# One fixed region per expert in the sorted rows, with 28 of 32 tiles routed at the end of the attention stage

## Chip, core and metric

One core of a Trainium2 chip runs the whole kernel as one launch. The metric is the device time in microseconds (us), from the first to the last instruction and what lies around them; lower is better.

## What is computed

A gated cross-attention block on 4096 tokens of 256 channels, and behind it a mixture of experts. The reference, cut to what matters here:

```
x = x + tanh(g_xattn) * attention(layernorm(x), ctx)       # 16 heads of 128, 4 KV heads
xf = layernorm(x)
probs = softmax(xf @ gate_w.T)                             # 8 experts
top_p, top_i = top_k(probs, 2)
y = sum over the 2 experts e of top_p * (silu(xf @ fc1[e].T) * (xf @ fc2[e].T)) @ proj[e].T
shared = silu(xf @ shared_fc1.T) * (xf @ shared_fc2.T) @ shared_proj.T
x = x + tanh(g_ffn) * (y + sigmoid(xf @ shared_gate_w.T) * shared)
```

An expert is 176 wide and the shared path 704 wide. Products are made of float32 values that are split in a high and a low part (`w_h`, `w_l`), with three matmuls for each product (`three_products`, L60 to L64).

## The kernel before

**Order of the work.** Two blocks of instructions follow each other. `attention_pass` takes the 32 tiles of 128 tokens, one step for each, with two more steps to drain: step t projects tile t, makes softmax, weighted values and output of tile t-1, and the router's logits of tile t-2 (`logits`). `ffn_pass` is then, on TensorE: a preparation that turns and splits the shared weights (`prep`, 9 pieces); `BEFORE` = 4 groups of 512 tokens through the shared path (`group(n)`); 36 pairs of 128-row blocks through the experts (`pair_steps`); 4 more shared groups; a tail on VectorE and the output queue. Each engine has its own program, written out in order, and semaphores tie them together.

**A shared group** has 6 chunks (`SH_CHUNKS`). For chunk c TensorE runs `up(n, c)` (12 matmuls of 512 columns), then `down(n, c - 2)` (12 of 256 columns). ScalarE makes the SiLU and the high part, VectorE the product `hid` and the low part: in VectorE's `group` the order within a chunk is product (L1557), `low` of the chunk ahead (L1524), then `routing(n, c)` in group 0. `down(n, c)` waits for `low(n, c)`. The experts' weights are turned beside groups 2 and 3 (`beside`, `turn_expert`, L1704 and L1711).

**Routing.** The two best experts of each token are found by compares on 128 x 256 values (`find`, `choose`, `without_first`), between the pieces of the preparation on VectorE. Group 0 then counts hits per tile with two matmuls (`count_hits`), adds up the tiles (`add_tiles`), counts each expert's blocks of 128 rows (`count_blocks`), from that the row at which each expert starts (`start_rows`), and each token's two rows (`places`, `place_of`, `slots`). Every routing instruction waits for the one ahead (`link`). GpSimd then writes each tile's rows to `sorted_x` by two indirect transfers per tile (L1264), from row buffers that SyncE fills (`load_rows`, L1170). The sorted rows are packed, so block b starts at row 128 b. SyncE loads a pair of blocks by one transfer (L1197) and stores its results to `sorted_y` by one (L1214). GpSimd gathers each tile's two result rows (L1272), and VectorE adds them with their gain (`add_picked`, L1539). GpSimd also clears unused rows of the experts' weights (L1257) at the start of `ffn_pass`. `sorted_x` is cleared during attention, 288 rows a step (L302).

**The end.** Result rows are added for group n itself in chunks 4 and 5 and for an older group in chunks 1 and 2. With 4 groups before and 4 behind the experts, the last older group is added after the last chunk: `add_picked(BEFORE - 1, ...)` on both sides of `close`.

Of the kernel before, what the change touches and what calls it, by code (L numbers as in the profile page):

```python
# [48 lines left out]
RAW_CHUNKS = 4  # L49
GROUP = 512  # L50
# [15 lines left out]

def attention_pass(nc, ins, kept, scratch):
# [7 lines left out]
    ZP = 96  # L75
    ZC = sorted_x.shape[0] * C // (T * ZP)

    with ExitStack() as es:
# [50 lines left out]
        zeros = sb("zeros", [ZP, ZC])  # L129
# [43 lines left out]
        zeros_ready = sem("zeros_ready")  # L173
        raw_fc_in, cleared, x1_out, x2_out = kept["raw_fc_in"], kept["cleared"], kept["x1_out"], kept["x2_out"]
# [3 lines left out]
        stage = es.enter_context(nc.sbuf_tensor("stage", [P, QF], F32))  # L178
# [70 lines left out]
        def _(sp):  # L249
# [36 lines left out]
            def step(k, p, t):  # L286
# [30 lines left out]
            sp.wait_ge(zeros_ready, 1)  # L317
            turns(step)(sp)

        @block.gpsimd  # L320
        def _(pool):
# [7 lines left out]
            pool.wait_ge(pool_consts, 3)  # L329
# [198 lines left out]
        def _(dve):  # L528
# [122 lines left out]

            def step(k, p, t):
                pk, pp = at(k, p, -1)
                nk, np_ = at(k, p, 1)
                first, second = (isinstance(t, int) and t == n for n in (0, 1))
                if first:
                    first_projections()
                if has(t, 0) and not first:
# [9 lines left out]
                if second:  # L668
                    split_low(WO_FIRST)
                if has(t, 0) and not first:  # L670
                    add_bias(t, 2)
                if has(t, -1):
# [3 lines left out]
                if has(t, 0) and not first:  # L676
                    add_bias(t, 3)
                for u in range(2):
# [16 lines left out]
                for u in range(2):  # L695
# [4 lines left out]
                    if has(t, -1):  # L700
                        heads = slice(u * Q8, u * Q8 + Q8)
                        for b in range(2):
# [4 lines left out]
                                              ot_h[:, heads, own], ALU.subtract).then_inc(o_split, 1)  # L707
                if has(t, 0):
# [35 lines left out]
        def _(pe):  # L744
# [104 lines left out]
            def step(k, p, t):  # L849
                pk, pp = at(k, p, -1)  # L850
                nk, np_ = at(k, p, 1)
                first, second = (isinstance(t, int) and t == n for n in (0, 1))
                for j in FIRST_ORDER if first else range(6):
# [57 lines left out]
def ffn_pass(nc, ins, kept, scratch, out):  # L911
# [3 lines left out]
    x2_dram, sorted_x, sorted_y, part_dram = scratch["x2"], scratch["sorted_x"], scratch["sorted_y"], scratch["part"]  # L915
    out_tok = out.rearrange("b s c -> (b s) c")
    ident, logits, tanh_g = kept["ident"], kept["logits"], kept["tanh_g"]
    NB = sorted_x.shape[0] // P
# [5 lines left out]
    BEFORE = NG - 4  # L924
    PAIRS = NB // 2
    LAG = 6
    BELOW_ALL = 1e30
    PE_PAIRS = 6

    with ExitStack() as es:  # L930
# [24 lines left out]
        small = [P, T, NE]  # L955
# [904 lines left out]
```

## Time and profile before

| | |
|---|---|
| median of 3 runs | 1128.99 us (1128.9 to 1131.96) |
| the profiled execution, its own time | 1127.39 us |
| its span, first to last instruction | 1125.7 us |
| TensorE busy in the span | 1081.6 us, 96% |
| VectorE, ScalarE, GpSimd busy | 829.9, 680.3, 687.4 us |
| read from and written to HBM | 62.76 and 50.33 MB |

A busy TensorE isn't TensorE at its peak. A row of the timeline gives start and duration in us, the engine, the line, the operation, output from inputs, and in brackets the idle time ahead of it and who ended it. "PEclk" is the granted share of TensorE's 2.4 GHz. "SPq" is a transfer issued on SyncE's queue. Names of tiles are given without their numbers.

### The profile page before, as it was taken

How to read it: one execution, taken by the hardware profiler on the slowest of the kernel's cores; microseconds unless marked ns; L12 is line 12 of the kernel's file. 1: busy time of each engine (PE TensorE's matmuls, PEld its weight loads, DVE VectorE, ACT ScalarE, POOL GpSimd, SP SyncE). 2: the span in 40 equal slices, each digit the busy share in tenths (PEclk: the TensorE clock that was granted, in tenths of full speed). 3: DMA queues.
4: the chain of work that ended last, by engine and by line, in shares of the span. 5: the costliest groups of instructions: out<-in, count | busy, mean ns of one | idle time of the engine just before them, and what ended most of it. 6: DMA issues, size and time to landing. Idle time of an engine off the chain costs nothing. (4 is left out here: it accounts for less than half of the span.)

```text
span 1125.7 us, 27463 instructions
## 1 busy us (share of the span) xinstructions
PE 1081.6 (96%) x8498; PEld 956.2 (85%) x8499; DVE 829.9 (74%) x1725; ACT 680.3 (60%) x2327; POOL 687.4 (61%) x881
## 2 busy tenths in 40 slices
PE   4899999999999999999999999878999999999997
PEld 3798888889888888888888889767887899998886
DVE  6878878887888788888878887746554666653767
ACT  4767776777677667767775776632344455554322
POOL 4777877777778777777787787731776000003775
PEclk9899999999999999999999999968999999999999
DMA  8111221121112111211211121035677344445664
GB/s 280 58 45 49 63 64 48 43 79 45 48 43 82 44 48 56 68 47 44 65 59 48 43 84 60 25 125 170 210 259 245 122 132 130 135 135 173 211 208 147
DMA packets 104113, 113.72 MB, mean 101 GB/s; under 512 B 10234, under 2 KB 90499, under 8 KB 104067
## 3 DMA queue, kind: packets, MB, share of 16 engines
q1 hardware_dynamic: 90626, 87.89, 24.6%
q0 software_dynamic: 6144, 16.79, 4.5%
q10 hardware_dynamic: 7296, 8.46, 2.4%
q8 instruction: 26, 0.43, 0.1%
q14 instruction: 21, 0.16, 0.0%
HBM read 62.76 MB, written 50.33 MB: 100 GB/s over the span
## 5 line engine op out<-in xcount | busy, mean ns | idle before, releaser
L416 ACT ACTIVATE sq_junk<-qk 128x128 bf16<-128x128 f32 x640 | 188.9, 298 | 52.8 <-DVE qk L577 52.8
L1272 POOL DMA_INDIRECT ex_all<-sorted_y,slot x64 | 67.0, 1046 | 176.7 <-DMA sorted_y<-raw_p 157.5
L361 POOL TENSOR_TENSOR rnorm<-meansq,neg_half 128x4 f32<-128x4 f32 x160 | 161.8, 1011 | 12.5
L62 PE MATMUL yb<-wo_h,ot_h 128*128 128x256 f32 x512 | 155.1, 303 | 0.0
L64 PE MATMUL yb<-wo_h,ot_l 128*128 128x256 f32 x512 | 144.6, 282 | 0.0
L63 PE MATMUL yb<-wo_l,ot_h 128*128 128x256 f32 x512 | 144.3, 282 | 0.0
L366 POOL TENSOR_TENSOR qk<-qk,rnorm 128x512 f32<-128x512 f32 x128 | 135.6, 1060 | 10.1
L562 DVE TENSOR_TENSOR qt_l<-turn,qt_h 128x512 f16<-128x512 f32 x128 | 85.6, 689 | 63.4 <-ACT qt_h L519 63.1
L416 ACT ACTIVATION_READ_ACCUMULATOR sq_junk<-qk 128x1 f32 x640 | 121.1, 189 | 0.0
L577 DVE TENSOR_TENSOR qk<-work,bias 128x512 f32<-128x512 f32 x160 | 106.0, 679 | 15.6 <-PE work L64 15.6
L343 POOL TENSOR_TENSOR probs<-probs,row_max 128x512 f32<-128x512 f32 x64 | 67.0, 1047 | 82.6 <-DVE row_max L601 82.6
L62 PE MATMUL work<-wq_h,xc_h 128*128 128x512 f32 x256 | 104.2, 407 | 3.6 <-DVE wq_l L538 3.6
L431 ACT ACTIVATE probs<-probs 128x512 f32<-128x512 f32 x64 | 40.0, 626 | 109.6 <-POOL probs L343 109.6
L350 POOL TENSOR_TENSOR probs<-probs,row_inv 128x512 f32<-128x512 f32 x64 | 69.0, 1078 | 55.4 <-DVE row_inv L586 55.3
L63 PE MATMUL work<-wq_l,xc_h 128*128 128x512 f32 x256 | 101.1, 395 | 0.0
L64 PE MATMUL work<-wq_h,xc_l 128*128 128x512 f32 x256 | 101.0, 395 | 0.0
L780 PE MATMUL turn<-ident,qk 128*128 128x128 f32 x640 | 96.8, 282 | 3.3 <-DVE xc_l L557 2.0
L62 PEld LDWEIGHTS yb<-wo_h,ot_h 128*128 128x128 f32 x512 | 97.5, 190 | 0.8 <-issue 0.5
L63 PEld LDWEIGHTS yb<-wo_l,ot_h 128*128 128x128 f32 x512 | 97.7, 191 | 0.0
L64 PEld LDWEIGHTS yb<-wo_h,ot_l 128*128 128x128 f32 x512 | 97.1, 190 | 0.0
L1305 ACT ACTIVATE act_s<-ps 128x512 f32<-128x512 f32 (+1 forms) x48 | 28.7, 598 | 109.6 <-PE ps L64 109.5
L519 ACT ACTIVATE qt_h<-turn 128x512 f16<-128x512 f32 x128 | 73.1, 595 | 36.0 <-PE turn L780 35.9
(221 smaller groups left out, 3450.0 us busy)
## 6 DMA issues: line engine op xcount, KB each, us to landing
sorted_x<-zeros SPq DMA_DIRECT2D x32, 288.0 KB, 2.7
raw_p<-sorted_x SPq DMA_DIRECT2D x36, 256.0 KB, 2.7
sorted_y<-raw_p SPq DMA_DIRECT2D x36, 256.0 KB, 2.2
xt<-in_x_dram SPq DMA_DIRECT2D x32, 128.0 KB, 2.1
ct<-in_ctx_dram SPq DMA_DIRECT2D x32, 128.0 KB, 2.2
xr<-in_x_dram SPq DMA_DIRECT2D x32, 128.0 KB, 2.0
x_scratch<-x SPq DMA_DIRECT2D x32, 128.0 KB, 1.7
x_scratch<-xn SPq DMA_DIRECT2D x32, 128.0 KB, 1.8
```

What stands on the lines that cost most here:

```text
L62: eng.matmul(out, stat_hi, mov_hi, start=first, stop=False)
L63: eng.matmul(out, stat_hi, mov_lo, start=False, stop=False)
L64: return eng.matmul(out, stat_lo, mov_hi, start=False, stop=last)
L343: pool.tensor_tensor(probs[:, heads, :], probs[:, heads, :], row_max[:, heads].unsqueeze(2).broadcast_to([P, Q8, SEQ]), ALU.subtract).then ...
L350: pool.tensor_tensor(probs[:, heads, :], probs[:, heads, :], row_inv[:, heads].unsqueeze(2).broadcast_to([P, Q8, SEQ]), ALU.mult).then_inc ...
L361: pool.tensor_tensor(rnorm[:, s], meansq[:, s], neg_half[:, s], ALU.pow).then_inc(rn_ready, 1)
L366: pool.tensor_tensor(part, part, rnorm[:, s].unsqueeze(2).broadcast_to([P, 4, HD]), ALU.mult).then_inc(normed, 1)
L416: ins_ = act.activation(sq_junk[:, col:col + HD], qk[:, col:col + HD], ACT.Square, scale=1.0 / QK_GAIN, accum_out=sumsq[:, 4 * j + h:4 * j ...
L519: act.activation(qt_h[:, :, 4 * j:4 * j + 4, :], turn[:, 1 - j % 2, :].rearrange("p (h b n) -> p b h n", h=4, b=2), ACT.Copy).then_inc(qk_ ...
L562: dve.tensor_tensor(qt_l[:, :, 4 * j:4 * j + 4, :], turn[:, 1 - j % 2, :].rearrange("p (h b n) -> p b h n", h=4, b=2), qt_h[:, :, 4 * j:4 ...
L577: dve.tensor_tensor(dst, work[:, bank_of[j], :], bias[:, col:col + BANK], ALU.add).then_inc(proj_taken, 1)
L780: ins_ = pe.transpose(turn[:, bank, i * P:i * P + P], qk[:, col + i * HD:col + (i + 1) * HD], ident[:, :])
```

## The change

- `sorted_x` becomes 8 regions of 4096 rows and 128 rows behind them (9216 rows before, 32896 now). Each step of attention clears 128 rows of each region, 1 MB by one transfer of 1 KB pieces; results go back into `sorted_x` in place of `sorted_y`.
- An expert's rows start at e x 4096, so a token's row doesn't need the counts of later tiles. The best experts of tiles 0 to 27 are found in VectorE's attention step 31 (`early_picks`, 14 linked instructions), TensorE counts them at the start of step 32, and their rows are made in step 32 (`early_slots`, 14 linked). Tiles 28 to 31 are done in `ffn_pass`, on 128 x 32 values (`late_picks`, `late_rows`).
- SyncE loads the first four row tiles ahead of group 0's tokens, and GpSimd starts to write rows without waiting for `slots_ready`, up to tile 27.
- A block's start row comes from a table (`rows`, made by `rows_of_blocks`), read into SyncE's registers by one instruction for every two pairs. Each pair is loaded and stored by 2 + 2 transfers of 128 rows instead of 1 + 1 of 256.
- `BEFORE` is 3, with 5 groups behind the experts. The experts' weights are turned beside groups 1 and 2. Older groups are added in chunks 2 and 3 of groups 4, 5 and 6; none is left for the end.
- GpSimd's four memsets of 2048 columns (`ep_h`, `ep_l`) go to VectorE, `routing(0, 3)`. ScalarE's two Exp of the routing go behind chunk 4 of group 0, which takes one table load for Exp and one back to SiLU.

```diff
@@ attention_pass, SyncE @@
-                    sp.dma_start(sorted_x[bass.ds(t * (ZP * ZC // C), ZP * ZC // C), :].rearrange(
-                        "(p a) c -> p (a c)", p=ZP), zeros[:, :]).then_inc(cleared, 16)
+                    sp.dma_start(sorted_x[0:NE * N, :].rearrange("(e r) c -> r e c", e=NE)[bass.ds(t * P, P), :, :],
+                                 zeros[:, :].unsqueeze(1).broadcast_to([P, NE, C])).then_inc(cleared, 16)
@@ attention_pass, VectorE @@
+            def early_slots():
+
+                dve.wait_ge(early_counted, 1)
+                mine = slice(T // 2, T // 2 + EARLY)
+                link(dve.tensor_copy(before[0][:, mine, :], own))
+                reach, i = 1, 0
+                while reach < T:
+                    link(dve.tensor_tensor(before[1 - i][:, mine, :], before[i][:, mine, :],
+                                           before[i][:, T // 2 - reach:T // 2 - reach + EARLY, :], ALU.add))
+                    reach, i = reach * 2, 1 - i
+                slots.places(dve, before[1][:, mine, :])
+                for s in range(2):
+                    slots.place_of(dve, s)
+                link(slots.rows(dve))
...
@@ ffn_pass @@
-    BEFORE = NG - 4
+    BEFORE = NG - 5
+    EARLY = T - LATE
...
-        beside = {(2 + m // 2 // SH_CHUNKS, m // 2 % SH_CHUNKS): (m, m + 1) for m in range(0, len(ex_prep), 2)}
+        beside = {(1 + m // 2 // SH_CHUNKS, m // 2 % SH_CHUNKS): (m, m + 1) for m in range(0, len(ex_prep), 2)}
...
@@ ffn_pass, SyncE @@
             attention_stored(sp)
+            for t in range(XR):
+                load_rows(t)
             load_tokens(sp, 0)
             load_job(sp, 0)
...
+            def load_row_numbers(k, m):
+                more = min(2 * LAG + 2, LAG + NB - 2 * m) if isinstance(m, int) else 2 * LAG + 2
+                row[0] = nc.values_load_multi_w_load_instructions(
+                    rows[0:1, bass.ds(k * 4, more)], engines=[mybir.EngineType.SP], min_val=0, max_val=NE * T * P,
+                    skip_runtime_bounds_check_because="at most the first row behind the last region")[1]
+
+            def load_pair(at_, half):
+
+                for b in range(2):
+                    sp.dma_start(xb[:, half, b, :], sorted_x[bass.ds(row[0][at_ + b], P), :]).then_inc(xb_in[half], 16)
@@ ffn_pass, GpSimd @@
-            pool.wait_ge(slots_ready, 1)
-
             for t in range(T):
+                if t == EARLY:
+                    pool.wait_ge(slots_ready, 1)
@@ ffn_pass, VectorE @@
                 elif (n, c) == (0, 3):
-                    place_of(0, pick1)
-                    slots()
+                    experts_of_blocks()
+                    for low_high in (ep_h, ep_l):
+                        for r0, r1 in ((32, 64), (64, P)):
+                            dve.memset(low_high[r0:r1, 1, :].bitcast(F32), 0.0).then_inc(zeroed, 1)
                 elif (n, c) == (0, 4):
+                    rows_of_blocks()
+                elif (n, c) == (0, 5):
                     shared_gates()
-                    experts_of_blocks()
-                elif (n, c) == (0, 5):
                     gains()
...
-                if n == NG - 1:
-                    add_picked(BEFORE - 1, (0, 1))
                 if n != BEFORE - 1:
                     close(n, j)
-                if n == NG - 1:
-                    add_picked(BEFORE - 1, (2, 3))
```

**VectorE, start of attention step 31**, before (`qk` is tile 31's projection with its bias, `row_sum` tile 30's softmax sums):

```order
L593 SCALAR_TENSOR_TENSOR probs<-work,w_small,mask 128x512 [waits p_turned,s_done]
L601 TENSOR_REDUCE row_max<-probs 128x8 [waits s_taken]
L577 TENSOR_TENSOR qk<-work,bias 128x512 [waits qk_turned,proj_done]
L577 TENSOR_TENSOR qk<-work,bias 128x512 [waits proj_done]
L664 TENSOR_SCALAR xn<-x,moments,rstd 128x256 [waits x2_turned,x2_rstd]
L583 TENSOR_REDUCE row_sum<-probs 128x8 [waits expd]
L586 RECIPROCAL row_inv<-row_sum 128x8 [waits probs_ready,summed]
L577 TENSOR_TENSOR qk<-work,bias 128x512 [waits proj_done]
L583 TENSOR_REDUCE row_sum<-probs 128x8 [waits expd]
```

and in the change:

```order
L760 MEMSET stage 128x128 [waits raw_l]
L760 MEMSET stage 128x128 [waits early_route]
L98 TENSOR_REDUCE cols<-logits 128x28 [waits lg_taken,pool_consts,early_route]
L102 TENSOR_TENSOR stage<-logits,cols 128x224 [waits early_route]
L103 TENSOR_TENSOR stage<-stage,rank 128x224 [waits early_route]
L664 TENSOR_TENSOR qk<-work,bias 128x512 [waits qk_turned,proj_done,early_route]
L664 TENSOR_TENSOR qk<-work,bias 128x512 [waits proj_done]
L805 TENSOR_SCALAR xn<-x,moments,rstd 128x256 [waits x2_turned,x2_rstd]
L670 TENSOR_REDUCE row_sum<-probs 128x8 [waits expd]
L673 RECIPROCAL row_inv<-row_sum 128x8 [waits probs_ready,summed]
L106 TENSOR_REDUCE cols<-stage 128x28
L107 TENSOR_TENSOR stage<-stage,cols 128x224 [waits early_route]
```

Five linked instructions stand ahead of the first bias add, two ahead of the third; two more stand ahead of the second row sum, two ahead of the fifth bias add, and three ahead of `kt_l`.

**VectorE, group 0, chunks 3 and 4** (`hid` is the chunk's product, `hid_l` the low part of the chunk before it), before:

```order
L1557 TENSOR_TENSOR hid<-ps,act_s 128x512 [waits silu_done,hid_low,h2_done,route]
L1524 TENSOR_TENSOR hid_l<-hid,hid_h 128x512 [waits hid_high]
L1484 TENSOR_TENSOR work<-pick,place 128x256
L1485 TENSOR_REDUCE slot_f<-work 128x32 [waits route]
L1484 TENSOR_TENSOR work<-pick,place 128x256 [waits route]
L1485 TENSOR_REDUCE slot_f<-work 128x32 [waits route]
L1489 CAST slot<-slot_f 128x64 [waits route]
L1557 TENSOR_TENSOR hid<-ps,act_s 128x512 [waits hid_low,silu_done,h2_done]
L1524 TENSOR_TENSOR hid_l<-hid,hid_h 128x512 [waits hid_high]
```

and in the change (`ex_all` holds the experts' weights):

```order
L1692 TENSOR_TENSOR hid<-ps,act_s 128x512 [waits silu_done,hid_low,h2_done,route]
L1661 TENSOR_TENSOR hid_l<-hid,hid_h 128x512 [waits hid_high]
L1621 TENSOR_TENSOR stage<-block_no,blocks 128x504
L1623 TENSOR_REDUCE expert_f<-stage 128x72 [waits route]
L1624 CAST expert<-expert_f 128x72 [waits route]
L1650 MEMSET ex_all 32x2048
L1650 MEMSET ex_all 64x2048
L1650 MEMSET ex_all 32x2048
L1650 MEMSET ex_all 64x2048
L1692 TENSOR_TENSOR hid<-ps,act_s 128x512 [waits hid_low,silu_done,h2_done]
L1661 TENSOR_TENSOR hid_l<-hid,hid_h 128x512 [waits hid_high]
L1628 TENSOR_TENSOR stage<-stage,n_blocks 128x504
```

The four memsets stand between chunk 3's product and its low part, where four instructions of 256 columns and a cast stood.

## Rows read from the trace of the kernel before

**Rows 1.** Windows by stage: start:end, length, busy us by engine (instructions), granted clock, DMA share, GB/s.

```profile
24.00:706.00 682.00, 676.10 (x5899) 593.95 (x5899) 564.23 (x1102) 486.90 (x1889) 518.65 (x698) 0.99 0.18 57
706.00:764.40 58.40, 42.97 (x311) 36.47 (x309) 37.55 (x91) 28.09 (x90) 28.29 (x35) 0.78 0.28 90
764.40:814.80 50.40, 50.34 (x265) 43.30 (x265) 29.12 (x63) 14.55 (x25) 21.97 (x22) 0.95 0.58 184
814.80:877.20 62.40, 62.30 (x353) 49.49 (x351) 30.75 (x62) 27.94 (x62) 41.34 (x43) 1.00 0.71 235
877.20:1022.50 145.30, 142.99 (x1078) 141.53 (x1078) 88.35 (x258) 82.72 (x178) 0.00 (x0) 1.00 0.43 136
1022.50:1118.30 95.80, 95.00 (x560) 83.66 (x560) 59.90 (x119) 29.88 (x52) 66.96 (x64) 1.00 0.60 190
```

**Rows 2.** VectorE's timeline, steps 31 and 32.

```profile
709.39 0.67 DVE L583 TENSOR_REDUCE row_sum<-probs 128x8 f32<-128x512 f32 x1
...
738.36 1.29 DVE L705 TENSOR_TENSOR ot_l<-work,ot_h 128x512 fp32r<-128x512 f32 x2 [1.24 <-ACT ot_h L490]
744.32 0.48 DVE L727 SCALAR_TENSOR_TENSOR x<-yb,tanh_g,xr 128x256 f32<-128x256 f32 x1 [4.67 <-PE yb L64]
```

**Rows 3.** GpSimd's timeline, step 31.

```profile
710.38 1.05 POOL L350 TENSOR_TENSOR probs<-probs,row_inv 128x512 f32<-128x512 f32 x1 [0.34 <-DVE row_inv L586]
...
722.10 1.28 POOL L393 TENSOR_TENSOR v_own<-v,v_own 128x512 fp32r<-128x512 f32 x1
```

**Rows 4.** TensorE's timeline, first turn of step 32.

```profile
728.77 0.55 PE L861 MATMUL yb<-ident,xn 128*128 128x128 f32 x2 [2.86 <-DVE xn L664]
```

**Rows 5.** Windows of TensorE's clock, columns as in rows 1.

```profile
728.00:730.00 2.00, 0.55 (x2) 0.20 (x2) 1.51 (x4) 0.35 (x1) 1.52 (x2) 0.74 0.00 0
...
768.00:770.00 2.00, 2.00 (x6) 1.57 (x5) 0.02 (x1) 0.02 (x1) 0.00 (x0) 0.52 1.16 336
```

**Rows 6.** VectorE's timeline, routing between the preparation's pieces.

```profile
756.12 0.41 DVE L1391 TENSOR_REDUCE col_place<-work 128x32 f32<-128x256 f32 x1
756.56 0.42 DVE L1392 TENSOR_TENSOR pick<-work,col_place 128x256 f32<-128x256 f32 x1
```

**Rows 7.** TensorE's timeline, group 0's first matmul.

```profile
764.46 0.79 PE L62 MATMUL ps<-xg_h,w_h 128*128 128x512 f32 x1 [2.54 <-DVE wp_l L1419]
```

**Rows 8.** DMA issues 753 to 757: KB each, us to landing.

```profile
xg_l<-x2l_scratch SPq DMA_DIRECT2D x1, 512.0 KB, 5.9
```

**Rows 9.** Groups by form: count, busy us, mean ns of one, idle before.

```profile
L1305 ACT ACT_TABLE_LOAD x1 | 1.3, 1283 | 0.0
...
L603 DVE MEMSET zeros<- 96x768 f32 x1 | 0.7, 698 | 1.0 <-PEq L1848 1.0
```

**Rows 10.** VectorE's timeline, group 0.

```profile
780.99 0.69 DVE L1557 TENSOR_TENSOR hid<-ps,act_s 128x512 f32<-128x512 f32 x1
...
787.03 0.68 DVE L1493 TENSOR_TENSOR work<-block_no,blocks 128x504 f32<-128x504 f32 x1
```

**Rows 11.** TensorE's timeline, `down(0, 3)` begins.

```profile
787.37 0.28 PE L1683 MATMUL ps<-wp_h,hid_h 128*128 128x256 f32 x1
```

**Rows 12.** Waits of SyncE's queue and TensorE: total us, times, longest.

```profile
SPq L1214 <- ACT raw_p L1348: 93.0, 36, 3.8
...
PE ps L1753 <- DMA raw_p<-sorted_x: 1.4, 1, 1.4
```

**Rows 13.** SyncE's queue, one issue of a pair's load.

```profile
897.19 0.39 SPq L1197 DMA_DIRECT2D raw_p<-sorted_x  x1
```

**Rows 14.** GpSimd's timeline, last of 64 writes, last of 64 gathers.

```profile
872.06 0.96 POOL L1264 DMA_INDIRECT sorted_x<-xrow,slot  x1 [0.30 <-issue]
...
1115.71 0.94 POOL L1272 DMA_INDIRECT ex_all<-sorted_y,slot  x1 [0.30 <-issue]
```

**Rows 15.** VectorE's timeline, the tail.

```profile
1116.47 3.25 DVE L1539 SCALAR_TENSOR_TENSOR raw_fc<-ex_all,gain,raw_fc 128x256 f32<-128x256 f32 x8
...
1121.33 1.66 DVE L1539 SCALAR_TENSOR_TENSOR raw_fc<-ex_all,gain,raw_fc 128x256 f32<-128x256 f32 x4
```

More of the change, by code:

```diff
@@ L64, in three_products, with routing_views @@
     return eng.matmul(out, stat_lo, mov_hi, start=False, stop=last)
+COLS = ("top1", "top2", "sum", "inv", "second", "place", "sig", "sinv")
+def routing_views(stage, T):
+    views, at_ = {}, 0
+    for name, n in (("pick1", T), ("pick2", T), ("place", T), ("hit", T), ("left", T),
+                    ("before0", T // 2 + T), ("before1", T // 2 + T)):
+        views[name] = stage[:, at_:at_ + n * NE].rearrange("p (t e) -> p t e", e=NE)
+        at_ += n * NE
+    views["of_block"] = stage[:, 3 * T * NE:5 * T * NE]
+    return views
@@ L650, in first_projections, with link, early_picks @@
                 x_lows(1)
+            chain = 0
+            def link(ins_):
+                nonlocal chain
+                chain += 1
+                ins_.then_inc(early_route, 1)
+                dve.wait_ge(early_route, chain)
+            early = slice(0, EARLY)
+            picks = Picks(kept, early, link)
+            own, under = (work[:, 4, i * T * NE:i * T * NE + EARLY * NE].rearrange("p (t e) -> p t e", e=NE)
+                          for i in range(2))
+            slots = Slots(kept, early, own, under, link)
+            before = [kept["routing"][f"before{i}"] for i in range(2)]
+            def early_picks(part):
+                if part == 0:
+                    dve.wait_ge(raw_l, len(pieces))
+                    for b in before:
+                        link(dve.memset(b[:, 0:T // 2, :], 0.0))
+                    dve.wait_ge(pool_consts, 5 + 2 * NE)
+                    dve.wait_ge(lg_taken, EARLY)
+                    picks.first(dve)
+                elif part == 1:
+                    picks.choose(dve, picks.pick1)
+                elif part == 2:
+                    picks.without_first(dve)
+                elif part == 3:
+                    picks.second(dve)
+                elif part == 4:
+                    picks.choose(dve, picks.pick2)
+                elif part == 5:
+                    link(picks.both(dve))
+                    assert chain == EARLY_HITS
+            def early_slots():
[11 more added lines that the diff above has]
+                link(slots.rows(dve))
             def step(k, p, t):
@@ L654, in step @@
                 nk, np_ = at(k, p, 1)
-                first, second = (isinstance(t, int) and t == n for n in (0, 1))
+                first, second, last = (isinstance(t, int) and t == n for n in (0, 1, T - 1))
                 if first:
                     first_projections()
+                if last:
+                    early_picks(0)
                 if has(t, 0) and not first:
@@ L707, in step @@
                                               ot_h[:, heads, own], ALU.subtract).then_inc(o_split, 1)
+                if last:
+                    early_picks(4)
+                    early_picks(5)
+                if isinstance(t, int) and t == T:
+                    early_slots()
                 if has(t, 0):
@@ L1189, in _ @@
             load_job(sp, 1)
[L1190 removed]
+            for t in range(XR + 2, T):
                 load_rows(t)
@@ L1226, in _ @@
                 load_job(sp, j)
-            for j in range(BEFORE, last - 1):
+            for j in range(BEFORE, last):
                 n = jobs[j][0]
```

304 lines of the change are left out of this document (173 added, 131 removed).

## Prediction

> **What bounds the kernel now.** I read the windows by stage first: they show where TensorE isn't full, because only there can a change of order gain. It is full from 764.4 to 1118.3 us, busy 350.6 of 353.9 us over four windows, and half idle at the turn from attention to the shared path: 42.97 of 58.4 us from 706 to 764.4, at a mean clock of 0.78 [rows 1]. Behind 1118.3 only VectorE and the output queue work, for 7.4 us (the span ends at 1125.7). The matmuls of the whole kernel stay the same (two small counting matmuls more), so the sum is made of what happens in three places: the end of attention with the preparation, the new order within group 0, and the tail. Then come the timelines of single engines there, and the waits.
>
> **GpSimd's transfers.** They are what the change works on. The 64 writes end at 873.0, 4 us ahead of the pair stage, and the 64 gathers at 1116.7, where the last shared group ends [rows 14]. Both fit, with nothing to spare. Moving the writes forward by some 30 us makes 3 groups enough ahead of the pairs: two groups with experts' turns beside them take 62.4 us, two others 50.4 [rows 1], so the pairs would start 87.6 us behind the first group's start, and 56 writes of 0.96 us with 0.30 between them [rows 14], 71 us from near 761, are through by 835. Five groups behind last some 120 us (four take 95.8), the gathers 64 times 0.94 and 0.30, 80 us. But none of these waits stands in TensorE's list today; what TensorE waits for at the pairs is 1.4 us of a load [rows 12]. Room was gained where little was lost; the gain that is left is at the tail.
>
> **Attention step 31, +3.6 us.** VectorE gets 14 linked instructions: two short memsets (0.2 each) and 12 of 224 columns. Of 256 columns one takes 0.42 and the next starts 0.44 behind it [rows 6]; for 224 I take 0.42, so 5.4 us in all. Five stand ahead of the first bias add: 1.6 us. Four more, 1.7 us, stand ahead of the second row sum (at 709.39 now [rows 2]), so it comes 3.3 us late. It releases GpSimd's multiply at 710.38, and GpSimd is then busy without a gap to 723.4 [rows 3]: its norms feed the turns of tile 31's queries, whose scores open the softmax that ends the stage. GpSimd has no slack, so 3.3 us go through, and VectorE's last three instructions (1.3 us, ahead of `kt_l`) add some 0.3. Bounds: 0, if TensorE's and VectorE's own slack took it all, and 5.4, if every instruction counted.
>
> **Step 32, +1.0 us.** `early_slots` stands where VectorE waits 4.67 us for the output projection: free at 739.65, needed at 744.32 [rows 2]. 13 instructions at 0.42 and a cast of 0.2 are 5.7 us, 1.0 more than the gap. Bounds 0 and 1.5. The counting matmuls lie in TensorE's 2.86 us of idle time at the start of that step [rows 4].
>
> **Preparation, -0.5 us.** Ten of VectorE's routing instructions leave the gaps between its pieces, 4.4 us at 0.44 [rows 6], and eleven of 32 columns come. VectorE's last piece is what releases group 0's first matmul at 764.46 [rows 7]. But TensorE's transposes there run at half clock, and the tokens of group 0, which land 5.9 us after their issue [rows 8], now go out behind four row loads, some 1.8 us of issue (0.39 and a gap each, [rows 13]) and 0.5 MB. I take 3 us later, near where the shorter preparation would end. Bounds: 4.4 gained, 1.5 lost.
>
> **Group 0, +7.7 us: the largest term.** Four memsets of 2048 columns stood on an idle GpSimd. They now stand on VectorE between the product of chunk 3 and its low part, which `down(0, 3)` waits for. The one VectorE memset of length took 698 ns for 768 columns [rows 9], so 2048 take 1.86, four 7.4. From the product at 780.99 [rows 10]: product and low part 1.2, two instructions of 504 columns at 0.7 (0.68 and its gap, [rows 10]) and a cast 1.6, memsets 7.4, product and low part of the next 1.25, which is 792.4. `down(0, 3)` begins at 787.37 now [rows 11]: TensorE has run out of other work (its next `up` is done too) and waits 5.0 us. In step 32 the clock fell after an idle 2.86 us: the granted clock of 728 to 730 is 0.74, half of it at 1.2 GHz [rows 4, 5]. It came back close to 770 (0.52 from 768 to 770), 5.5 us after group 0 began [rows 5, 7]. So I expect a fall here too, and 5.5 us at half speed lose 2.7. That is long enough to hide the second thing, `rows_of_blocks` with the gates behind it (5 us of VectorE) and ScalarE's two table loads, 1.28 us each [rows 9]. Bounds: 0.8, if a memset went twice as fast, and 9, if the low part of chunk 5 were waited for as well.
>
> The Trainium skill, "VectorE: DVE Perf Modes", section "Zero memsets can be issued as uint32 (trn2)", says that a memset takes one cycle per element whatever its type; at the 0.96 GHz of the same page an estimate for 2048 columns is 2.13 us, and the sum would be 1.1 us higher. The row has 698 ns for 768 columns, under the 800 of that rule.
>
> **Start of the pairs, +0.9 us.** The first pair now needs a register read and two issues. A second issue is some 0.45 us [rows 13]; the register read has no row on SyncE; I take as much again. Bounds 0.4 and 3. In the loop SyncE waits 93.0 us in 36 pairs for results, 2.6 a pair [rows 12], and the new load and store issues take 0.9 of it: nothing. A load has two pairs' time to land. If the cover were gone, each us over it would cost 36.
>
> **Clearing 32 MB more, 0.** Attention's DMA engines are busy 0.18 of the time from 24 to 706 us, at 57 GB/s [rows 1]; 1 MB more in each of its 31 steps of 22 us is under 50 GB/s. No engine waits for it, and SyncE's wait for space would only delay loads that have a step in hand.
>
> **Tail, -2.9 us.** Eight adds stand ahead of `close` and four behind it [rows 15]; four stay. `close` could begin at 1118.1, but TensorE's last matmul ends at 1118.3, the end of the last window [rows 1]: 1118.4 instead of 1119.75, and the 1.6 us of the last four go.
>
> **Sum.** 3.6 + 1.0 - 0.5 + 7.7 + 0.9 - 2.9 = +9.8. Against the profiled execution's 1127.39 that is 1137.2. The median of the runs shown is 1.6 us higher, so the median becomes 1138.8. A measurement of this kernel can tell about 0.3%, 3.4 us, from no change: faster is below 1125.6, slower above 1132.4.
>
> **Rivals.**
> 1. *The new work is absorbed.* VectorE is busy 37.55 of 58.4 us from 706 to 764.4 [rows 1], and takes the picks in its idle time (+0.8); the clock doesn't fall in group 0 (+5.0). With the other terms 1129.0 + 0.8 + 1.0 - 0.5 + 5.0 + 0.5 - 2.9 = 1132. For it: TensorE's 1.4 us of idle time at 877 left the clock at 1.00 [rows 1, 12]. Against it: GpSimd's chain without a gap. 0.17, two thirds of it in the band.
> 2. *The preparation was the price (faster).* If VectorE's pieces alone set the time to 764.46, and the tokens land early enough, 4.4 us are gained there. It decides if memsets are short too (TensorE waits under 1 us at `down(0, 3)`) and the picks are absorbed: 1129.0 + 0.8 - 4.4 + 0.8 + 0.4 - 2.9 = 1124. For it: TensorE's 2.54 us of wait for VectorE [rows 7]. 0.13.
> 3. *SyncE becomes the bound of the pairs.* A register read of more than 3.4 us per two pairs (twice 2.6 less 0.9, [rows 12, 13]) would do it; each us more costs 18: about 1157 at 1 us. 0.06.
> 4. *Clearing costs attention*, 0.5 us in each of 32 steps: 1155. Against it: 0.18 of DMA. 0.05.
> 5. *It doesn't do what it says*: the early picks don't let the writes begin early, since the row loads come late, and the terms cancel: 1129. 0.07.
>
> The forecast has 0.52. Slower: 0.50 of it, rivals 3 and 4, and part of 1: 0.67. Faster: rival 2, 0.13. The rest, 0.20, is the same. The range goes from 1127, inside the band below rival 1, to 1148, the forecast with its terms at their upper ends; it leaves out most of rival 2 and rivals 3 and 4.
>
> **What would show it.** In the changed profile: TensorE's largest single wait behind the preparation at `down(0, 3)`, released by VectorE's `hid_l`, near 5 us, four VectorE memsets near 1.86 us ahead of it, and the granted clock at 0.5 for some us behind; row sums of step 31 3 us late against their bias adds, and attention's end 4 to 5 us later; first matmul of group 0 near 768.5; writes over by 840, and no wait for them; pairs at 3.96 us; last `close` without adds around it. The forecast is wrong if the wait in group 0 is under 3 us, or if a pair takes longer.

## The result and the profile after

The changed kernel takes **1147.9 us** (median of 4 runs, 1146.5 to 1148.24), the kernel before 1128.95 beside it (1128.57 to 1131.96): ratio 1.016, 95% interval 1.014 to 1.0179. It is slower, as forecast (1138.8, range 1127 to 1148), but by 19.0 us where the sum had 9.8. The median lies 0.1 us inside the upper end of the range. The profiled execution took 1146.5 us, with a span of 1144.7 against 1125.7.

The windows by stage, cut where the stages now end (columns as in [rows 1]: start:end, length, busy us by engine with instructions, granted clock, DMA share, GB/s):

```profile
24.00:705.30 681.30, 674.97 (x5893) 593.22 (x5892) 564.36 (x1102) 485.71 (x1883) 515.30 (x696) 0.99 0.29 93
705.30:769.70 64.40, 45.73 (x312) 39.49 (x311) 45.04 (x109) 28.04 (x88) 25.43 (x33) 0.76 0.26 76
769.70:797.70 28.00, 21.78 (x106) 18.15 (x106) 18.23 (x36) 9.35 (x15) 13.99 (x15) 0.93 0.75 255
797.70:803.70 6.00, 5.95 (x20) 5.27 (x21) 5.56 (x16) 1.11 (x3) 4.77 (x5) 0.51 0.43 145
803.70:871.80 68.10, 64.08 (x357) 50.54 (x356) 33.99 (x69) 28.66 (x64) 39.79 (x41) 1.00 0.66 214
871.80:876.00 4.20, 4.14 (x23) 4.14 (x24) 0.69 (x1) 0.65 (x2) 0.00 (x0) 0.59 0.36 99
876.00:1022.50 146.50, 145.84 (x1084) 144.38 (x1083) 87.22 (x255) 82.62 (x178) 0.00 (x0) 1.00 0.42 132
1022.50:1140.40 117.90, 117.11 (x669) 102.02 (x667) 71.73 (x140) 35.63 (x61) 64.46 (x64) 1.00 0.53 165
```

The turn takes 64.4 us where it took 58.4 [rows 1]. Two new stretches run at half the clock, 797.7 to 803.7 (0.51) and 871.8 to 876.0 (0.59), and TensorE was idle ahead of both. TensorE's waits from 700 us on (total us, times, longest):

```profile
PE yb L1020 <- DVE xn L805: 7.1, 3, 2.9
PE ps L1813 <- DVE hid_l L1661: 7.0, 2, 6.2
PE ps L1883 <- DMA raw_p<-sorted_x: 4.0, 1, 4.0
PE turn L974 <- POOL probs L437: 2.9, 3, 1.6
PE ps L64 <- DMA xg_l<-x2l_scratch: 2.4, 1, 2.4
PE ps L1766 <- DMA raw_fc<-in_L_ffn_shared_fc_dram: 2.4, 1, 2.4
```

The second is `down(0, 3)` with 6.25 us (the other 0.75 stand in the last group, as 0.80 do in the kernel before), the third the start of the pairs (1.4 in [rows 12]), the fifth the first matmul of group 0, which now waits for its tokens and not for VectorE [rows 7]. The last is a wait of the preparation for shared weights, which the kernel before doesn't have. VectorE in front of `down(0, 3)` (start, length, engine and line, operation; in brackets the idle time before it):

```profile
787.20 0.20 DVE L1624 CAST expert<-expert_f 128x72 int32<-128x72 f32 x1
787.88 1.76 DVE L1650 MEMSET ex_all<- 32x2048 f32 x1 [0.48 <-issue]
790.12 1.76 DVE L1650 MEMSET ex_all<- 64x2048 f32 x1 [0.48 <-issue]
792.37 1.76 DVE L1650 MEMSET ex_all<- 32x2048 f32 x1 [0.48 <-issue]
794.62 1.76 DVE L1650 MEMSET ex_all<- 64x2048 f32 x1 [0.48 <-issue]
796.41 0.69 DVE L1692 TENSOR_TENSOR hid<-ps,act_s 128x512 f32<-128x512 f32 x1
797.02 0.68 DVE L1661 TENSOR_TENSOR hid_l<-hid,hid_h 128x512 fp32r<-128x512 f32 x1
```

One memset is busy 1.76 us, but the next starts 2.25 us behind it: four take 9.0 us with the idle time ahead of each, and the wait ends with `hid_l`, at 797.75.

**Attention step 31.** VectorE's bias adds come behind the picks, and some of its linked instructions are much longer than their kind:

```profile
707.16 1.29 DVE L664 TENSOR_TENSOR qk<-work,bias 128x512 f32<-128x512 f32 x2
...
709.52 0.33 DVE L106 TENSOR_REDUCE cols<-stage 128x28 f32<-128x224 f32 x1
709.89 1.08 DVE L107 TENSOR_TENSOR stage<-stage,cols 128x224 f32<-128x224 f32 x1
...
712.45 0.69 DVE L670 TENSOR_REDUCE row_sum<-probs 128x8 f32<-128x512 f32 x1
...
713.85 0.90 DVE L102 TENSOR_TENSOR stage<-stage,cols 128x224 f32<-128x224 f32 x1
...
722.02 0.39 DVE L107 TENSOR_TENSOR stage<-stage,cols 128x224 f32<-128x224 f32 x1
722.44 0.39 DVE L117 TENSOR_TENSOR stage<-stage 128x224 f32<-128x224 f32 x1
...
729.39 0.69 DVE L688 TENSOR_REDUCE row_max<-probs 128x8 f32<-128x512 f32 x1
...
749.92 0.48 DVE L879 SCALAR_TENSOR_TENSOR x<-yb,tanh_g,xr 128x256 f32<-128x256 f32 x1
```

GpSimd in the same stretch:

```profile
709.68 1.04 POOL L437 TENSOR_TENSOR probs<-probs,row_inv 128x512 f32<-128x512 f32 x1 [3.23 <-DVE row_inv L673]
713.46 1.04 POOL L437 TENSOR_TENSOR probs<-probs,row_inv 128x512 f32<-128x512 f32 x1 [2.73 <-DVE row_inv L673]
...
725.61 1.28 POOL L480 TENSOR_TENSOR v_own<-v,v_own 128x512 fp32r<-128x512 f32 x1
```

L107 takes 0.39 us at 722.02 and 1.08 where GpSimd's multiply of 512 columns runs beside it (709.68 to 710.72), L102 0.90 beside the next multiply. The Trainium skill, "SBUF — State Buffer", section "Who interferes with whom", says that a VectorE instruction with two inputs in SBUF contends with a GpSimd instruction that reads SBUF. The trace agrees for these multiplies; beside GpSimd's work on 4 columns (from 722.12 on) L117 keeps its 0.39 us. GpSimd's second multiply is 3.1 us later than in [rows 3], its last operation 3.5 us, and the softmax of tile 31 with it: `row_max` starts 4.25 us later than before (725.14 there). The step had begun 1.2 us earlier than before, so it costs 5.5 us. (The lead is there from the first tiles on, and it isn't the change's. Executions differ there: the first tile's `x` stands at 60.3 to 62.1 us in the four traces with the attention of the kernel before, and at 59.9 to 63.5 in the ten with that of the change. From there to the `x` of tile 29 it is 642.4 to 642.6 and 642.1 to 642.4 us.)

**The clock in step 31.** Before the change TensorE is busy all through this step, at a granted clock of 1.00:

```profile
703.93:725.75 21.82, 21.79 (x197) 19.16 (x193) 16.83 (x33) 15.41 (x61) 16.18 (x21) 1.00 0.10 32
```

In the changed kernel it is idle for 1.7, 0.7 and 1.3 us between 706.7 and 716.6, and behind that the clock is at its lower level (0.51) for 3 us, from 718.7 to 721.7. The kernel of experiment 1 has the same instructions here, and there the lower level lasts 6 us. The same window, first in the changed kernel, then in `memsets_gpsimd`:

```profile
717.40:723.40 6.00, 6.00 (x45) 5.62 (x42) 4.81 (x10) 4.72 (x16) 5.69 (x8) 0.72 0.30 90
```

```profile
717.40:723.40 6.00, 6.00 (x35) 5.52 (x34) 4.33 (x9) 4.60 (x15) 5.64 (x8) 0.50 0.29 90
```

VectorE's rows agree within 0.1 us up to 717.4; behind the longer stretch `row_max` comes 1.45 us later in its step. So the lower clock goes through to the softmax. Of the six traces with this attention two have the short stretch, and take 47.2 us from the `x` of tile 29 to that of tile 31; four have the long one, and take 49.0 or 49.1. The kernel before takes 40.4. The end of attention thus costs 6.8 us in the profiled execution, which was the shortest of its four, and 8.6 in others; what decides between the two stays open.

**GpSimd's writes.** The forecast had the first 56 through by 835 and all over by 840. The 56th ends at 847.8, the last at 860.1:

```profile
780.29 0.96 POOL L1426 DMA_INDIRECT sorted_x<-xrow,slot  x1 [0.30 <-issue]
788.87 0.96 POOL L1426 DMA_INDIRECT sorted_x<-xrow,slot  x1 [7.62 <-DMA xrow<-x_scratch]
...
859.10 0.96 POOL L1426 DMA_INDIRECT sorted_x<-xrow,slot  x1 [0.30 <-issue]
```

They start at 764.0, and wait 22.1 us in all for loads of rows: 6.7 ahead of the first, 7.6 at tile 6, whose load stands in SyncE's queue behind the experts' weights and the tokens of group 1.

**Every matmul behind the preparation is a little longer.** This is a plain group behind the pairs, before (1050.9 on) and after (1071.3 on), each with all its matmuls and a clock of 1.00 throughout:

```profile
1050.90:1073.90 23.00, 23.00 (x137) 20.23 (x136) 15.89 (x32) 7.03 (x12) 17.82 (x18) 1.00 0.73 230
```

```profile
1071.30:1094.80 23.50, 23.50 (x136) 20.51 (x135) 15.93 (x32) 7.03 (x12) 18.02 (x19) 1.00 0.77 234
```

The first matmuls of successive groups stand 22.95 us apart before and 23.55 after. Nobody waits: 43 pitches of each 512-column matmul average 0.2293 us before and 0.2334 after, those of 256 columns 0.1151 and 0.1199. The last group, beside which no gather runs (DMA share 0.07), is as slow. Nothing in the diff touches these matmuls, but it moved the tiles of the second stage in SBUF.

**The tail** ends as forecast. TensorE's last matmul ends at 1140.36, and four adds follow it:

```profile
1138.43 1.67 DVE L1674 SCALAR_TENSOR_TENSOR xy<-ex_all,gain,xy 128x256 f32<-128x256 f32 x4
1140.50 1.66 DVE L1719 SCALAR_TENSOR_TENSOR xy<-ps,sgate,xy 128x256 f32<-128x256 f32 x4 [0.40 <-PE ps L1815]
```

The account of the 19.0 us, by the two traces: start of attention -1.2 (a difference of the two executions, see above), step 31 +5.5, step 32 +1.3, preparation -0.3 (group 0 begins at 769.73); from there to the pairs +10.9; pairs +3.0; groups behind +2.8 (five times 0.55); tail -3.0. For the +10.9 there are 6.25 at `down(0, 3)`, 2.6 more of wait at the pairs, up to 1.6 in three groups of slower matmuls, and the clock (2.9 lost behind the wait, 1.1 less than before at the start of group 0): 12.2, so 1.3 of it overlaps or is put too high. The +3.0 of the pairs are 1.7 at half clock and some 1.3 of slower matmuls: the median pair takes 4.00 us and not 3.96, and 4.00 too in `before_shifted` (experiment 5), where only the tiles are moved.

### The profile page after: what moved, and what is told of

The parts are those of the page before. It is cut to its first block and busy times, and to the rows that moved or that the text cites. A ratio compares the mean times of both kernels' runs of the same rounds, so it can differ in the third digit from the quotient of the medians.

```text
span 1144.7 us, 27765 instructions
## 1 busy us (share of the span) xinstructions
PE 1092.5 (95%) x8502; PEld 966.2 (84%) x8503; DVE 844.2 (74%) x1751; ACT 683.0 (60%) x2329; POOL 676.1 (59%) x893
## 3 DMA queue, kind: packets, MB, share of 16 engines
HBM read 62.24 MB, written 74.06 MB: 119 GB/s over the span
## 5 line engine op out<-in xcount | busy, mean ns | idle before, releaser
L1434 POOL DMA_INDIRECT ex_all<-sorted_x,slot x64 | 64.5, 1007 | 186.8 <-issue 186.8
```

## Experiments

Each edit is made to the changed kernel unless it says otherwise. Ratios are against runs of the kernel before on the same chip (1128.2 to 1128.5 us); the changed kernel has 1.016.

**1. The four long memsets back on GpSimd, ahead of its writes** (`memsets_gpsimd`).

```diff
 # GpSimd, ahead of its writes
+            step_ = 2
+            for low_high in (ep_h, ep_l):
+                for r0, r1 in ((32, 64), (64, P)):
+                    pool.wait_ge(consts_made, step_)
+                    pool.memset(low_high[r0:r1, 1, :].bitcast(F32), 0.0).then_inc(consts_made, 1)
+                    step_ += 1
...
 # VectorE, routing(0, 3)
-                    for low_high in (ep_h, ep_l):
-                        for r0, r1 in ((32, 64), (64, P)):
-                            dve.memset(low_high[r0:r1, 1, :].bitcast(F32), 0.0).then_inc(zeroed, 1)
```

> The changed kernel with one edit: the four memsets of 2048 columns stand on GpSimd again, ahead of its scatters, on their own count. Theory (memsets on VectorE are the price of group 0): the wait of 6.25 us at down(0, 3) falls to under 1 us, the clock doesn't fall behind it, and group 0 ends 8 to 9 us earlier: 1139.4 us against 1147.9. Rival (the wait is the rest of the routing or the clock): it falls by less than half, and the time is over 1144. The scatters begin 7 us later and still end ahead of 862, so the pairs don't wait for them.

1144.85 us, ratio 1.0143 (1.0126 to 1.016). The theory of the wait held: TensorE waits nowhere within group 0 (the 0.7 us below stand in the last group), and from its first matmul to where it comes to the pairs it takes 89.2 us instead of 98.2. Its time didn't: 3 us came of 8 to 9. TensorE's waits:

```profile
PE ps L1886 <- DMA raw_p<-sorted_x: 9.0, 1, 9.0
PE ps L1816 <- DVE hid_l L1664: 0.7, 1, 0.7
```

TensorE now waits 9.0 us for the pairs' first load, 5.0 more than in the changed kernel. I had written that the writes would end ahead of 862 without harm. They ended at 863.7, and experiment 7 shows that such a late end bounds the pairs. This execution also had the long stretch at the lower clock in step 31.

**2. The same memsets in GpSimd's gap at tile 6** (`memsets_in_stall`): the loop above stands inside `for t in range(T)`, under `if t == 6`.

> The changed kernel with the four long memsets on GpSimd, but between the scatters of tiles 5 and 6, where it stood idle for 7.6 to 8.6 us waiting for a load of rows. Theory (the edit that put them ahead of all scatters took the 6.25 us out of group 0 and lost most of it at the pairs, whose first load waited for a last scatter that had moved from 860.1 to 863.7): the wait at down(0, 3) is under 1 us, the last scatter ends within 1 us of where it ends in the changed kernel, TensorE waits 4 to 6 us at the pairs, and the time is 1140 us, against 1144.9 with the memsets ahead and 1147.9 without the edit. Rival (the pairs' start is set by something else, so that all that group 0 gains is lost there): the wait at the pairs is over 8 us and the time over 1144.

1144.84 us, ratio 1.0138 (1.0121 to 1.0155): the rival's time, with a wait at the pairs of 7.8 us, just short of its 8. The last write ended at 862.6, 2.6 us later than in the changed kernel and not within 1. From group 0 to the pairs TensorE took 89.2 us again. So of the 9 us gained there 5.0 and 3.8 are lost at the pairs in the two kernels, wherever GpSimd does the memsets.

**3. The early picks in VectorE's waits** (`picks_in_gaps`).

```diff
-                if last:
-                    early_picks(0)
...
                     q_low(t, 0)
...
+                    if last:
+                        early_picks(0)
                     q_low(t, 1)
+                    if last:
+                        early_picks(1)
                     q_low(t, 2)
```

Parts 2 to 5 stand likewise in step 32: ahead of the second row sum, of the two `pt_l` and of `ot_l`; the counting matmuls stand ahead of the output projection.

> The changed kernel with the early picks moved: parts 0 and 1 stand in step 31 at VectorE's two waits for the queries' high parts, parts 2 to 5 in step 32 at its waits, and the counting matmuls behind the weighted values of step 32. Theory (what costs in step 31 is the place ahead of the bias adds and row sums): row_max of tile 31 comes some 5 us earlier, step 32 gives back up to 1 us, and the time is 1143 us against 1147.9. Rival (14 more instructions cost their 5.9 us wherever they stand, as the stage has no slack): the last x1 of attention stands where it stood, within 1 us, and the time is over 1147.

1142.84 us, ratio 1.0132 (1.0115 to 1.0149), as the theory had it. From the `x` of tile 29 to that of tile 31 it takes 43.3 us; 40.4 before, 47.2 or 49.0 after. The picks and the slots together cost 6.8 us or more in one place and 2.9 in another. In step 31 TensorE has work again, and the clock stays up:

```profile
702.20:725.00 22.80, 21.91 (x195) 19.09 (x192) 19.79 (x39) 15.49 (x61) 16.51 (x21) 1.00 0.10 31
```

**4. The row numbers read earlier** (`numbers_early`).

```diff
             sp.wait_ge(experts_ready, 2)
+            load_row_numbers(0, 0)
             sp.wait_ge(ex_turned, len(ex_prep))
-            load_row_numbers(0, 0)
```

> The changed kernel with SyncE's first read of the row numbers moved ahead of its wait for the last turn of the experts' weights. Theory (TensorE's 3.97 us at the start of the pairs are the read on SyncE between the release and the first load): the first load goes out 2 us earlier, the wait is near 2 us, and with less time at half clock behind it the kernel takes 1145 us against 1147.9. Rival (it is the landing of the loads, now two for a pair): the wait stays over 3.5 us and the time within 1 us of 1147.9.

1147.65 us, ratio 1.0165 (1.0148 to 1.0182): no gain that can be seen, as its four times lie 3 us apart in two pairs (1145.8 and 1146.5, 1148.8 twice). The first load went out 0.2 us behind the last turn instead of 2.0, so the read is worth 1.8 us there. But from that load to the first matmul it took 4.4 us where it had taken 3.4, and the wait was 3.2 where it had been 4.0. One issue on SyncE took 1.89 us there, 1.03 at most in the changed kernel, and 0.35 as a rule; what lengthens it stays open. Neither theory covers this.

**5. Addresses.** Five kernels with nothing but unused tiles added. `align_w` tries the address modulo 64:

```diff
+        pad_w = sb("pad_w", [P, 8])
         w12_h, w12_l = sb("w12_h", [P, SH_CHUNKS, 2 * KC, P], F32R), sb("w12_l", [P, SH_CHUNKS, 2 * KC, P], F32R)
...
+        pad_x = sb("pad_x", [P, 8])
         weight = sb("weight", [P, T, NE])
```

> The changed kernel with two paddings of 32 bytes per partition, one ahead of the weights of the shared path and one behind the raw weights. The shared weights and the expert weights, which the change moved from an address of 32 modulo 64 to one of 0, stand at 32 again, and the token tiles stay at 32. Theory (the matmuls of the groups behind the pairs start 4 to 5 ns later each because of where their operands lie): a group takes 23.0 us as before instead of 23.55, and the kernel 1143.5 us against 1147.9. Rival (the address has no part in it): a group stays at 23.5, and the time within 1 us of 1147.9.

1146.74 us, ratio 1.0163 (1.0146 to 1.018). A group took 23.4 us; modulo 64 isn't the rule. `place_1k` has pads of 120 and 168 words in the same two places, and `before_shifted` has pads of 136 and 88 words in the kernel before.

> The changed kernel with paddings of 480 and 672 bytes per partition: the shared and expert weights, and all tiles from the token tiles on, have the addresses modulo 1024 that they have in the kernel before. Theory (the matmuls of the shared groups start 4 to 5 ns later each because of where the operands lie in SBUF): groups behind the pairs take 23.0 us instead of 23.5 and the time is 1143.5 against 1147.9. Rival (no part of the address below 1024 matters): 23.5 us and the time unchanged.

> The kernel before with paddings of 544 and 352 bytes per partition, so that weights and token tiles have the addresses modulo 1024 of the changed kernel, and nothing else is different. Theory (addresses): its groups take 23.5 us instead of 23.0 and it takes 4 us more, 1132.5 us. Rival (not addresses): 23.0 us and the time of the kernel before, 1128.5.

`place_1k`: 1143.86 us, ratio 1.0136 (1.012 to 1.0153), 4 us less. `before_shifted`: 1133.15 us, ratio 1.0043 (1.0026 to 1.006), 4.7 us more, and its groups are those of the changed kernel:

```profile
1054.40:1077.90 23.50, 23.50 (x136) 20.51 (x135) 15.91 (x32) 7.03 (x12) 18.01 (x19) 1.00 0.75 237
```

`place_1k` has 23.0 to 23.25 from group to group:

```profile
1046.80:1070.00 23.20, 23.20 (x136) 20.34 (x136) 15.92 (x32) 7.04 (x12) 18.02 (x18) 1.00 0.72 218
```

So about 4 to 5 of the 19 us come from where the tiles lie, and from nothing that the change computes. Two more kernels ask for the rule (pads of 40 and 112, 40 and 240 words in the kernel before):

> The kernel before with paddings of 160 and 448 bytes per partition, so that the shared and expert weights and the token and hidden tiles all begin at multiples of 1024; nothing else differs. The addresses modulo 1024 of weights and token tiles were 864 and 416 in the kernel before (distance 448 one way), 384 and 288 in the changed one (distance 96), which cost 4.7 us. Theory 1 (what counts is that both begin at round addresses): groups at 23.0 us or less and a time of 1128 or below. Theory 2 (what counts is the distance modulo 1024, and near distances are the slow ones): groups at 23.5 us or more, 1133 us or above.

> The same with the weights at 0 and the token and hidden tiles at 512 modulo 1024. Theory 2 (the distance counts, far is fast): groups at 23.0 us or less, 1128 us or below, and faster than before_place_a by 4 to 5 us. Theory 1 (round addresses): the same time as before_place_a within 1 us. If neither differs from the kernel before, the rule is another one, and only the fact that the place matters stands.

1130.59 us, ratio 1.0012 (0.9999 to 1.0024), and 1129.62, ratio 1.0009 (0.9998 to 1.0019); groups of 23.24 us in both. The two distances give the same, against theory 2, and neither reaches the 22.95 of the kernel before, against theory 1. The rule stays open. Only this stands: in seven kernels the same matmuls took 22.95, 23.0 to 23.25, 23.24 (twice), 23.4 and 23.55 us (twice) a group. And the two kinds of matmul move apart: in `before_place_a` one of 512 columns takes 0.229 us as in the kernel before, one of 256 columns 0.120 as in the changed one.

**6. Four edits at once** (`mended`): memsets at tile 6, picks in the waits, numbers read earlier, and `load_tokens(sp, 0)` ahead of the row loads.

> The changed kernel with four edits at once: memsets on GpSimd between the scatters of tiles 5 and 6, early picks in VectorE's waits, row numbers read ahead of the last turn, and the tokens of group 0 loaded ahead of the rows. Theory (the terms of step 31 and of group 0 are separate): -5 for the picks, -8 for the memsets, -1 to -2 for the tokens: 1133 to 1135 us, still over the 1128.5 of the kernel before, because step 32, the pairs' start and the slower matmuls remain. Rival (the pairs' start is bound by the scatters, so whatever is gained ahead of it is lost there): over 1138.

1142.48 us, ratio 1.0117 (1.01 to 1.0134): the rival again. TensorE's wait at the pairs, and GpSimd's last write:

```profile
PE ps L1886 <- DMA raw_p<-sorted_x: 12.3, 1, 12.3
```

```profile
861.72 0.96 POOL L1432 DMA_INDIRECT sorted_x<-xrow,slot  x1 [0.31 <-issue]
```

TensorE comes to the pairs at 856.6 and stands there until 868.9. Three causes were possible (writes, the last turns, the loads' landing), so the next run takes the writes away.

**7. Half of the writes left out** (`half_scatters`).

```diff
-                for s in range(2):
+                for s in range(1):
                     pool.indirect_dma_start(sorted_x, bass.IndirectOffsetOnAxis(ap=slot[:, s, t:t + 1], axis=0),
```

> The kernel with the four edits at once (mended), and of the 64 scatters of rows only the 32 of the first pick; those of the second are left out, so that half of the sorted rows are never written. Everything else is issued as there. Theory (behind the edits the pairs wait 12.35 us for the chain of scatters on GpSimd, whose last ends at 862.7): the chain ends ahead of 835, the wait at the pairs is under 4 us, and the time is 1134 us against 1142.5. Rival (the wait comes from the experts' last turns, the read of the row numbers or the landing of the loads): the wait stays over 8 us and the time over 1139.

1132.32 us, ratio 1.0034 (1.0022 to 1.0046). The chain of writes ended at 825.7 and the wait was 2.7 us. This settles it for `mended`: behind the other edits the pairs wait for GpSimd's writes, and nothing else there costs over 3 us.

```profile
PE ps L1886 <- DMA raw_p<-sorted_x: 2.7, 1, 2.7
```

**8. The best of it** (`best`): one memset in each of the chunks 1 to 4 of group 0 on VectorE, picks in the waits, numbers read early, `place_1k`'s addresses, and the first four row loads on ScalarE's queue, into a buffer at another place (which moves the tiles behind it), with one more wait of GpSimd for the clearing ahead of its first write. Cut to the memsets and the row loads:

```diff
+                if n == 0 and 1 <= c <= 4:
+                    low_high, (r0, r1) = ((ep_h, ep_l)[(c - 1) // 2], ((32, 64), (64, P))[(c - 1) % 2])
+                    dve.memset(low_high[r0:r1, 1, :].bitcast(F32), 0.0).then_inc(zeroed, 1)
...
         def _(act):
+            for p in range(2):
+                act.wait_ge(kept["x1_out"][p], 16 * T - 32)
+            for t in range(XR):
+                act.dma_start(xrow[:, t, :], x2_dram[t * P:(t + 1) * P, :]).then_inc(xrow_in[t], 16)
             attention_stored(act)
```

> The changed kernel with what the runs point to: the four long memsets on VectorE, one in each of the chunks 1 to 4 of group 0; early picks in VectorE's waits; row numbers read early; the first four loads of rows issued by ScalarE's queue at the start of the stage, without waiting for the last tile's stores, into a buffer that doesn't lie on the last tile's; the addresses modulo 1024 of the kernel before. Theory (pairs bound by the scatters' chain, memsets harmless when spread, addresses worth 4 us): the first scatter starts 5 us earlier, the last ends near 852, the wait at down(0, 3) is under 1 us and that at the pairs under 5, and the time is 1130 us, the same as the kernel before within 0.3%. Rival (memsets on VectorE cost their 9 us in whatever chunk, or the scatters are as late as ever): over 1135 us.

1133.78 us, ratio 1.0044 (1.0028 to 1.006). It takes back 14 of the 19 us, and is still slower than the kernel before. The writes start at 759.3 and end at 855.0. TensorE's waits from 750 to 875:

```profile
PE ps L1769 <- DMA raw_fc<-in_L_ffn_shared_fc_dram: 4.0, 1, 4.0
PE ps L1886 <- DMA raw_p<-sorted_x: 2.8, 1, 2.8
PE ps L64 <- DVE wp_l L1560: 2.0, 1, 2.0
PE ps L1816 <- DVE hid_l L1664: 1.9, 1, 1.9
```

The wait at the pairs is short, as the theory has it; that at `hid_l` is 1.9, over the 1 it allowed. The last weights of the preparation come 4.0 us late, where they came 2.4 us late in the changed kernel and in time before; the row loads go out ahead of them, which would explain it, but no run took that apart. By the two traces the span is 5.7 us over that of the kernel before: 3.1 for tiles 30 and 31, 0.9 in the preparation, 3.2 from group 0 to the pairs, 1.6 in the pairs, 0.7 in the groups behind, -3.0 at the tail, and -0.6 ahead of tile 30. No kernel of the study beats the one before.

## Why the prediction was right in sign and half in size

- **Step 31**, forecast 3.6, measured 5.5. The mechanism was the one named: the second row sum, GpSimd's chain, the softmax. Experiment 3 shows that it is the place of the picks and not their number. Two things are missing in the term. The duration of the linked instructions was taken as 0.42 us for each, from a row where GpSimd ran nothing beside [rows 6]; beside GpSimd's multiplies two of them took 1.08 and 0.90, 1.1 us more in sum. And TensorE's clock was put at nothing in this step: the half clock of 3 us loses TensorE 1.5, and where it lasts 6 us the step costs 7.0 instead of 5.5. In experiment 3, where TensorE has no such idle time, it doesn't fall.
- **Step 32**, forecast 1.0, measured 1.3; **tail**, forecast -2.9, measured -3.0. Both mechanisms as written.
- **Preparation**, forecast -0.5, measured -0.3. Its limit moved from VectorE's pieces to the tokens, as said: they land late behind four row loads.
- **Group 0**, forecast 7.7 (5.0 of wait and 2.7 of clock). The wait was 6.25, the half-clock stretch behind it 6.0 us long (0.51), which is a loss of 2.9. Against that the first stretch at half clock, at the start of group 0, was shorter than before, some 3.0 us and not 5.5 (granted clock 0.66 over 4.7 us, 0.55 over 6.0 before), which gives back 1.1. The term was right within 1 us. It missed the 0.48 us between two memsets; the sum took 1.86 for each where the pitch is 2.25. Four of 1.86 fall 1.6 us short of the measured 9.0, since 698 ns for one memset say nothing of a pitch. By the section of the Trainium skill that the prediction quotes ("VectorE: DVE Perf Modes", "Zero memsets can be issued as uint32 (trn2)") an estimate for four is 8.5 us, 0.5 short; measured are 1.76 busy and 2.25 of pitch, on either side of its 2.13.
- **Start of the pairs**, forecast 0.9, measured 4.3: 2.6 more of wait and 1.7 lost at half clock. The clock was left out of the term, though the sum counted it for the wait in group 0; the one row on this place had 1.4 us of idle time that cost nothing. Experiment 4 gives the read its size, 1.8 us between release and first load.
- **Writes**: "through by 835" was wrong by 13 us for the 56 writes, "over by 840" by 20 for all. The sum took the pitch of 1.26 us, which held, and left out that each write needs a load of rows, whose place in SyncE's queue I hadn't followed. In the changed kernel this cost nothing. It is why the mended versions gained so little (experiments 1, 2, 6, 7): the writes had a few us of room before the pairs, not thirty. (From the end of the last write to the pairs' first matmul it was 6.3 us in `mended`, where they are the bound, and 11.8 in the changed kernel.)
- **Not in the sum at all**: addresses, about 4.7 us (experiment 5). With the pairs' start (3.4 too little), step 31 (1.9) and 0.4 in smaller terms that is 10.4; the lead of -1.2, which is luck of that execution, leaves the 9.2 us that were missing.
- **Range**: its upper end is said to be the forecast with its terms at their upper ends. These are 5.4, 1.5, 1.5, 9, 3 and -2.9, in sum 17.5, which is 1146.5 and not 1148. The measured 1147.9 is above that: that it lies in the range is luck, as the addresses stood in no term.
- **Rivals**: 3 (SyncE bounds the pairs) and 4 (clearing costs attention) are out: the pairs' windows are full, and the steps of attention take 22.17 us in both kernels. In 4 the bytes were too high, too: what is written to HBM rises from 50.33 to 74.06 MB, by 24 and not by 32. Rival 1 needed a clock that doesn't fall in group 0 (its sum comes to 1132.9, not 1132, just outside the band), rival 2 a wait under 1 us at `down(0, 3)`: the clock fell, and the wait was 6.25. Rival 5 needed late writes and terms that cancel; the writes began 3 us behind the prediction's "near 761", and the terms didn't.

## What to carry to other kernels

A sum of terms should hold one for what nobody edits: when a change adds or removes tiles, compare the pitch of matmuls that it doesn't touch, and if it moved, try other placements before judging the change (padding back modulo 1024 gave 4 of the 19 us here).

Where work is moved onto an engine in the middle of a step, its cost is set by the place: in front of waits the picks and slots cost 2.9 us here, in front of instructions that another engine waits for 6.8 or more. There an instruction with two inputs in SBUF was itself longer beside GpSimd's multiplies, and TensorE, idle where it had been busy, lost clock behind that. So look at the granted clock in every step that gets idle time, and in more than one execution.

Before room is counted on ("the writes will be over early"), follow the chain back to the loads that feed it and their place in the queue. A fix that ends one wait can only gain what the next chain leaves.

## What was unexpected of the hardware

- The pitch of fp32r matmuls depends on where the tiles lie in SBUF: 0.2293 or 0.2334 us for 512 columns, 0.1151 or 0.1199 for 256, at a clock of 1.00, between the kernel before and the changed one. Moving nothing but the tiles gives the slow pitches to the kernel before, and most of the fast ones back to the changed one.
- Four VectorE memsets of 2048 columns in a row have 0.48 us of idle time ahead of each, put down to issue and not to another engine. The instructions of 512 columns behind them have none.
- The same instructions with the same idle times of TensorE ahead (step 31) had 3 us at the lower clock in two traces and 6 in four, and the step took 1.5 us longer with 6.
- One read of row numbers on SyncE between a release and the first load cost 1.8 us.
